# The schedule of a shared PSUM bank in a Flamingo block: projections moved apart, routing one step later

### What does this kernel compute?

```python
def ref(x, ctx, g_xattn, g_ffn, ...):          # x, ctx: 8 x 512 x 256
    x = x + tanh(g_xattn) * cross(layernorm(x), ctx, ctx)   # 16 heads of 16
    return x + tanh(g_ffn) * ffn(layernorm(x), ...)

def ffn(x, wq, wk, wv, wo, w_router, wg, wu, wd, g1, g2):
    h = x + attention(rmsnorm(x, g1))    # q, k, v projections, rotation of q and k, causal
    y = rmsnorm(h, g2)                   # scores, softmax, values, output projection wo
    topw, topi = top_k(softmax(y @ w_router), 2)            # 8 experts
    return h + sum over the two experts of topw * (silu(y @ wg) * (y @ wu)) @ wd
```

### What was edited?

The tables get new units and stages. In the regular steps the query projection of batch b moves from units 80 and 85 of step b-1 to 113 and 119, the key projection from 105 and 117 of step b-1 to 13 and 22 of step b, and the output projection from 60 and 66 to 91 and 97, with their transposes. The value projection stays within three units of its place. The transposes of the normalised rows, the router logits, the choice, the ranks and the places of batch b move from step b+1 to step b+2, and the scatter from step b+2 to b+3; the last batches have rows of their own. The pieces of the expert weights that GpSimd splits are dealt out otherwise among the stages. The logits now wait for the bank by its turn number. The store of one batch's base rows stands a little later in one step.

```diff
@@ -141,29 +141,36 @@
 BATCHES = range(B)
 REGULAR_OWN = range(1, LAST - 1)
 
-X_STATS = {b: at(b - 4, 68) if b > 2 else at(-1, 36) for b in range(2, B)}
-X_TURNS = {1: at(-1, 2, 6), 2: at(-1, 50, 54), 3: at(0, 44, 48), **{b: at(b - 3, 4, 8) for b in range(4, B)}}
-C_TURNS = {1: at(-1, 26, 30), 2: at(-1, 66, 70), 3: at(0, 52, 56), **{b: at(b - 3, 26, 30) for b in range(4, B)}}
-X1_SUMS = {b: at(b - 2, 118, 128) for b in BATCHES} | {0: at(-1, 112, 114), 1: at(0, 46, 48), LAST: at(LAST - 2, 112, 114)}
+X_STATS = {b: at(b - 4, 84) if b > 3 else at(-1, 68 if b == 3 else 36) for b in range(2, B)}
+X_TURNS = {1: at(-1, 2, 6), 2: at(-1, 50, 54), 3: at(0, 45, 50), **{b: at(b - 3, 4, 9) for b in range(4, B)}}
+C_TURNS = {1: at(-1, 26, 30), 2: at(-1, 66, 70), 3: at(0, 54, 58), **{b: at(b - 3, 27, 31) for b in range(4, B)}}
+X1_SUMS = {b: at(b - 2, 112, 116) for b in BATCHES} | {0: at(-1, 112, 114), 1: at(0, 46, 48), LAST: at(LAST - 2, 112, 114)}
 X1_ENDS = {b: at(b - 1, 4) for b in BATCHES} | {0: at(-1, 116), 1: at(0, 50), LAST: at(LAST - 2, 116)}
 HN1_ROWS = {b: at(b - 1, 20) for b in BATCHES} | {0: at(0, 0), 1: at(0, 60), LAST: at(LAST - 1, 0)}
-HN1_TURNS = {b: at(b - 1, 72, 76) for b in REGULAR_OWN} | {0: at(0, 4, 8), LAST - 1: at(LAST - 2, 44, 48), LAST: at(LAST - 1, 4, 8)}
-Q_HALVES = {b: at(b - 1, 80, 85) for b in REGULAR_OWN} | {0: at(0, 12, 17), LAST - 1: at(LAST - 2, 52, 57), LAST: at(LAST - 1, 12, 17)}
-K_HALVES = {b: at(b - 1, 105, 117) for b in REGULAR_OWN} | {0: at(0, 22, 27), LAST - 1: at(LAST - 2, 82, 87), LAST: at(LAST - 1, 22, 27)}
-V_HALVES = {b: at(b, 33, 38) for b in BATCHES} | {LAST - 1: at(LAST - 2, 118, 123), LAST: at(LAST - 1, 33, 38)}
-ATT_TURNS = {b: at(b + 1, 52, 56) for b in BATCHES} | {LAST - 3: at(LAST - 2, 62, 66), LAST - 1: at(LAST - 1, 114, 118), LAST: at(LAST, 48, 52)}
-WO_HALVES = {b: at(b + 1, 60, 66) for b in BATCHES} | {LAST - 3: at(LAST - 2, 70, 75), LAST - 1: at(LAST - 1, 122, 128), LAST: at(LAST, 56, 61)}
-H_SUMS = {b: at(b + 1, 63, 69) for b in BATCHES} | {LAST - 3: at(LAST - 2, 73, 78), LAST - 1: at(LAST - 1, 125, 131), LAST: at(LAST, 59, 64)}
-H_SQUARES = {b: at(b + 1, 71) for b in BATCHES} | {LAST - 3: at(LAST - 2, 80), LAST - 1: at(LAST, 5), LAST: at(LAST, 66)}
-HN2_TURNS = {b: at(b + 1, 90, 94) for b in BATCHES} | {LAST - 3: at(LAST - 2, 94, 98), LAST - 1: at(LAST, 18, 22), LAST: at(LAST, 78, 82)}
-LOGITS = {b: at(b + 1, 98) for b in BATCHES} | {LAST - 3: at(LAST - 2, 102), LAST - 1: at(LAST, 27), LAST: at(LAST, 87)}
-CHOICES = {b: at(b + 1, 100, 102, 104) for b in BATCHES} | {LAST - 3: at(LAST - 2, 104, 106, 108), LAST - 1: at(LAST, 29, 31, 33),
-                                                          LAST: at(LAST, 89, 91, 93)}
-RANKS = {b: at(b + 1, 110) for b in BATCHES} | {LAST - 2: at(LAST - 1, 107), LAST - 1: at(LAST, 36), LAST: at(LAST, 96)}
-PLACES = {b: at(b + 1, 113, 115, 122) for b in BATCHES} | {LAST - 2: at(LAST - 1, 109, 110, 112), LAST - 1: at(LAST, 39, 40, 41),
-                                                         LAST: at(LAST, 98, 99, 100)}
-
-XQ_STAGE = {b: stage(b - 4, 4) if b > 2 else stage(-1, 2) for b in range(2, B)}
+HN1_TURNS = {b: at(b - 1, 104, 108) for b in REGULAR_OWN} | {0: at(0, 4, 8), LAST - 1: at(LAST - 2, 47, 51), LAST: at(LAST - 1, 4, 8)}
+Q_HALVES = {b: at(b - 1, 113, 119) for b in REGULAR_OWN} | {0: at(0, 12, 17), LAST - 1: at(LAST - 2, 56, 61), LAST: at(LAST - 1, 12, 17)}
+K_HALVES = {b: at(b, 13, 22) for b in REGULAR_OWN} | {0: at(0, 22, 27), LAST - 1: at(LAST - 2, 72, 77), LAST: at(LAST - 1, 22, 27)}
+V_HALVES = {b: at(b, 35, 41) for b in BATCHES} | {0: at(0, 33, 39), LAST - 2: at(LAST - 2, 34, 38), LAST - 1: at(LAST - 2, 118, 123),
+                                                  LAST: at(LAST - 1, 45, 49)}
+ATT_TURNS = {b: at(b + 1, 78, 82) for b in BATCHES} | {LAST - 3: at(LAST - 2, 84, 89), LAST - 2: at(LAST - 1, 52, 57), LAST - 1: at(LAST - 1, 115, 119),
+                                                       LAST: at(LAST, 48, 52)}
+WO_HALVES = {b: at(b + 1, 91, 97) for b in BATCHES} | {LAST - 3: at(LAST - 2, 98, 104), LAST - 2: at(LAST - 1, 70, 75), LAST - 1: at(LAST - 1, 123, 129),
+                                                       LAST: at(LAST, 56, 61)}
+H_SUMS = {b: at(b + 1, 94, 100) for b in BATCHES} | {LAST - 3: at(LAST - 2, 101, 107), LAST - 2: at(LAST - 1, 73, 78), LAST - 1: at(LAST - 1, 126, 132),
+                                                     LAST: at(LAST, 59, 64)}
+H_SQUARES = {b: at(b + 1, 103) for b in BATCHES} | {LAST - 3: at(LAST - 2, 110), LAST - 2: at(LAST - 1, 80), LAST - 1: at(LAST, 6), LAST: at(LAST, 66)}
+HN2_TURNS = {b: at(b + 2, 64, 69) for b in BATCHES} | {LAST - 4: at(LAST - 2, 16, 28), LAST - 3: at(LAST - 1, 32, 36),
+                                                       LAST - 2: at(LAST - 1, 93, 97), LAST - 1: at(LAST, 18, 22), LAST: at(LAST, 78, 82)}
+LOGITS = {b: at(b + 2, 74) for b in BATCHES} | {LAST - 4: at(LAST - 2, 32), LAST - 3: at(LAST - 1, 41), LAST - 2: at(LAST - 1, 101),
+                                                LAST - 1: at(LAST, 27), LAST: at(LAST, 87)}
+CHOICES = {b: at(b + 2, 76, 78, 80) for b in BATCHES} | {LAST - 4: at(LAST - 2, 34, 36, 37), LAST - 3: at(LAST - 1, 43, 45, 47),
+                                                         LAST - 2: at(LAST - 1, 103, 104, 106), LAST - 1: at(LAST, 29, 31, 33), LAST: at(LAST, 89, 91, 93)}
+RANKS = {b: at(b + 2, 86) for b in BATCHES} | {LAST - 4: at(LAST - 2, 43), LAST - 3: at(LAST - 1, 60), LAST - 2: at(LAST - 1, 110),
+                                               LAST - 1: at(LAST, 36), LAST: at(LAST, 96)}
+PLACES = {b: at(b + 2, 88, 104, 107) for b in BATCHES} | {LAST - 4: at(LAST - 2, 45, 49, 52), LAST - 3: at(LAST - 1, 63, 65, 67),
+                                                          LAST - 2: at(LAST - 1, 112, 113, 116), LAST - 1: at(LAST, 39, 40, 41), LAST: at(LAST, 98, 99, 100)}
+
+XQ_STAGE = {b: stage(b - 4, 5) if b > 3 else stage(-1, 4 if b == 3 else 2) for b in range(2, B)}
 X_STAGE = {1: stage(-1, 0), 2: stage(-1, 4), **{b: stage(b - 3, 2 + (b == 3)) for b in range(3, B)}}
 C_STAGE = {1: stage(-1, 2), 2: stage(-1, 5), **{b: stage(b - 3, 3 + (b == 3)) for b in range(3, B)}}
 V_STAGE = {1: stage(-1, 1), **{b: stage(b - 3, 5) for b in range(2, B)}}
@@ -171,18 +178,21 @@
 ROTATE_STAGES = {b: (stage(b, 0), stage(b, 1), stage(b, 1), stage(b, 2)) for b in REGULAR_OWN} | \
     {b: (stage(i, s), stage(i, s), stage(i, s + 1), stage(i, s + 1)) for b, i, s in ((0, 0, 1), (LAST, LAST - 1, 1))} | \
     {LAST - 1: (stage(LAST - 2, 4), stage(LAST - 2, 4), stage(LAST - 2, 5), stage(LAST - 2, 6))}
-HN2_STAGE = {b: stage(b + 1, 4) for b in BATCHES} | {LAST - 3: stage(LAST - 2, 5), LAST - 1: stage(LAST, 0), LAST: stage(LAST, 4)}
-BASE_STAGE = {b: stage(b + 1, 5) for b in BATCHES} | {LAST - 1: stage(LAST, 1), LAST: stage(LAST + 1, 0)}
-SCATTER_STAGES = {b: (stage(b + 2, 5), stage(b + 2, 6)) for b in BATCHES} | \
-    {LAST - 4: (stage(LAST - 2, 2), stage(LAST - 2, 3)), LAST - 3: (stage(LAST - 1, 2), stage(LAST - 1, 4)),
-     LAST - 2: (stage(LAST - 1, 7), stage(LAST, 0)), LAST - 1: (stage(LAST, 3),) * 2, LAST: (stage(LAST, 7),) * 2}
-PIECES_IN_STEP = {-1: (0, 0, 1, 1, 1, 1, 1, 1), 0: (2, 0, 0, 0, 1, 2, 2, 2), LAST - 2: (0, 0, 2, 2, 0, 0, 2, 1),
-                  LAST - 1: (2, 0, 0, 2, 1, 2, 2, 1), LAST: (0,) * 8}
+HN2_STAGE = {b: stage(b + 1, 7) for b in BATCHES} | {LAST - 2: stage(LAST - 1, 5), LAST - 1: stage(LAST, 0), LAST: stage(LAST, 4)}
+BASE_STAGE = {b: stage(b + 1, 7) for b in BATCHES} | {LAST - 3: stage(LAST - 1, 0), LAST - 2: stage(LAST - 1, 6), LAST - 1: stage(LAST, 1),
+                                                      LAST: stage(LAST + 1, 0)}
+SCATTER_STAGES = {b: (stage(b + 3, 4), stage(b + 3, 5)) for b in BATCHES} | \
+    {LAST - 5: (stage(LAST - 2, 2), stage(LAST - 2, 3)), LAST - 4: (stage(LAST - 2, 7), stage(LAST - 1, 0)),
+     LAST - 3: (stage(LAST - 1, 4), stage(LAST - 1, 4)), LAST - 2: (stage(LAST - 1, 7), stage(LAST, 0)),
+     LAST - 1: (stage(LAST, 3),) * 2, LAST: (stage(LAST, 7),) * 2}
+PIECES_IN_STEP = {-1: (0, 0, 1, 1, 1, 1, 1, 1), 0: (2, 0, 0, 0, 1, 2, 2, 2), LAST - 2: (0, 0, 2, 2, 0, 1, 2, 0),
+                  LAST - 1: (0, 0, 0, 3, 2, 2, 2, 1), LAST: (0,) * 8}
+STEP_PIECES = (0, 0, 0, 1, 2, 1, 3, 1)
 
 
 def pieces_in(st):
 
-    count = lambda n: PIECES_IN_STEP.get(n // 8, (0, 0, 0, 2, 3, 2, 1, 0))[n % 8]
+    count = lambda n: PIECES_IN_STEP.get(n // 8, STEP_PIECES)[n % 8]
     done = sum(count(n) for n in range(stage(-1, 0), st))
     return range(done, done + count(st))
 
@@ -860,7 +870,7 @@
                     send_neg(step, 0)
                     if i + 3 < B:
                         load_ctx(i + 3)
-                    if i > 1:
+                    if 1 < i < LAST - 1:
                         send_base(i - 2)
                     if in_halves:
                         keep(own)
@@ -872,6 +882,8 @@
                     send_neg(step, 1)
                     if not in_halves:
```

(5 more changed lines are left out.)

### Where does the old version spend its time?

One profiled execution on the slowest core, in us unless ns is written; L12 is line 12 of the kernel. 1 busy time (PEld: TensorE's weight loads), 2 busy tenths in 40 slices (PEclk: granted clock), 3 DMA queues, 4 the chain that ended last, 5 costly groups with the idle time before them and its releaser, 6 DMA issues.

```text
span 1580.2 us, 31721 instructions
## 1 busy us (share of the span) xinstructions
PE 1439.8 (91%) x9439; PEld 885.4 (56%) x9439; DVE 973.7 (62%) x2329; ACT 778.6 (49%) x1782; POOL 881.9 (56%) x1147
## 2 busy tenths in 40 slices
PE   3999999999999999998999998855999999999997
PEld 1332334444444444444444555434999999999996
DVE  5888757657757756865866656224555555555553
ACT  1576665665665664674666555521333333333332
POOL 7475767974977976886779676533222222222122
PEclk9999999999999999999999999966999999999999
DMA  6656365473574564574563555246242554355220
GB/s 198 185 168 185 97 189 181 137 235 106 180 227 141 181 204 147 164 211 143 167 197 106 187 155 164 82 178 203 41 147 46 147 150 134 56 150 150 40 41 11
DMA packets 116518, 230.20 MB, mean 146 GB/s; under 512 B 20101, under 2 KB 82949, under 8 KB 114310
## 3 DMA queue, kind: packets, MB, share of 16 engines
q1 hardware_dynamic: 79378, 148.44, 30.8%
q0 software_dynamic: 26032, 69.82, 16.1%
q10 hardware_dynamic: 10948, 9.92, 2.4%
HBM read 135.10 MB, written 93.14 MB: 144 GB/s over the span
## 4 chain that ended last, share of the span: by engine, by line
PE 70%; DVE 9%; POOL 7%; issue 6%; ACT 3%; DMA 3%; SPq 1%; another core or an unknown queue 0%; ACTq 0%; POOLq 0%; DVEq 0%
PE pv_ps L1008 10%; PE pv_ps L713 9%; PE max_ps L689 9%; PE key_ps L689 9%; PE max_ps L970 9%; PE key_ps L987 8%; DVE neg L1296 4%; PE aux L1056 3%; PE aux L1047 3%; PE turn_ps L702 2%; PE aux L1040 2%; ACT probs L1179 2%; POOL rows_in L1703 1%; PE key_ps L990 1%; PE turn_ps L1033 1%
## 5 line engine op out<-in xcount | busy, mean ns | idle before, releaser
L1296 DVE TENSOR_REDUCE neg<-max_ps 128x1 f32<-128x512 f32 (+3 forms) x864 | 542.4, 665 | 281.2 <-PE max_ps L973 177.3
L1179 ACT ACTIVATE probs<-key_ps 128x512 f32<-128x512 f32 (+3 forms) x1024 | 499.7, 519 | 377.8 <-PE key_ps L990 179.2
L970 PE MATMUL max_ps<-k_stack,q_stack 96*128 96x512 bf16 (+3 forms) x1024 | 357.1, 353 | 30.5 <-DVE neg L1296 15.9
L987 PE MATMUL key_ps<-q_stack,k_stack 99*128 99x512 bf16 (+3 forms) x1024 | 352.5, 345 | 22.6 <-ACT probs L1179 14.7
L556 POOL DMA_INDIRECT out<-part,whose x71 | 110.2, 1552 | 377.2 <-DVE part L589 305.0
L970 PEld LDWEIGHTS max_ps<-k_stack,q_stack 96*128 96x128 bf16 x1024 | 101.3, 99 | 221.8 <-DVE neg L1296 121.2
L987 PEld LDWEIGHTS key_ps<-q_stack,k_stack 99*128 99x128 bf16 x1024 | 100.9, 99 | 121.3 <-ACT probs L1179 55.5
L713 PE MATMUL pv_ps<-weights,hidden_t 128*128 x1207 | 161.9, 288 | 1.4 <-DVE hidden_t L609 1.4
L689 PE MATMUL max_ps<-weights,rows_t 128*128 x642 | 153.5, 384 | 3.1 <-DVE rows_t L580 3.1
L689 PE MATMUL key_ps<-weights,rows_t 128*128 x636 | 150.2, 380 | 1.0 <-DVE rows_t L580 1.0
L713 PEld LDWEIGHTS pv_ps<-weights,hidden_t 128*128 128x128 f32 x1207 | 149.0, 191 | 1.7 <-issue 1.7
(11 more groups left out here) (213 smaller groups left out, 2109.5 us busy)
## 6 DMA issues: line engine op xcount, KB each, us to landing
w_split<-w_parts POOLq DMA_DIRECT2D x32, 704.0 KB, 6.2
weights<-w_split SPq DMA_DIRECT2D x8, 2816.0 KB
weights<-w_split SPq DMA_DIRECT2D x8, 1280.0 KB
rows<-rows_in ACTq DMA_DIRECT2D x71, 129.0 KB
w_split<-w_parts POOLq DMA_DIRECT2D x16, 512.0 KB, 3.9
kept_sb<-kept SPq DMA_DIRECT2D x16, 512.0 KB
parts_cross_k<-parts_k SPq DMA_DIRECT2D x48, 128.0 KB
parts_cross_q<-parts_q SPq DMA_DIRECT2D x48, 128.0 KB
```

The lines of the kernel that those rows point to most:

```text
L970: r = mm(ps[:, 0:keys], q_stack[g][0:KROWS, hd, qt * P:(qt + 1) * P], k_stack[g][0:KROWS, hd, 0:keys], start=True, stop=not own)
L987: r = mm(ps[:, q0:S], k_stack[g][0:KROWS + NEGROWS, hd, kt * P:(kt + 1) * P], q_stack[g][0:KROWS + NEGROWS, hd, q0:S], start=True, stop=no ...
L1179: act.activation(probs[:, kt % 2, hd, q0:S], key_ps[j % 2][:, q0:S], ACT.Exp).then_inc(m["exp_done"], 1)
L1296: v.tensor_reduce(neg[:, g % 2, hd - place_:hd + 1, qt], scores, op=ALU.max, axis=AX.X, negate=True).then_inc(m["max_red"], many)
```

### What were the times without the change?

| | us |
|---|---|
| time, median of 3 runs | 1582.99 (1582.34 to 1585.77) |
| the profiled execution, its own time | 1582.7 |
| its span in the trace | 1580.2 |
| PE busy in the span | 1439.8 (91%) |
| DVE (VectorE) busy | 973.7 (62%) |
| POOL (GpSimd) busy | 881.9 (56%) |
| ACT (ScalarE) busy | 778.6 (49%) |

### Faster or slower?

The edit cost 1.1% of the run time.

The changed kernel takes 1599.6 us (median of 7 runs, 1593.4 to 1606.0), the kernel before 1582.3 us (7 runs, 1576.5 to 1585.8). The ratio is 1.0111, with a 95% interval of 1.0086 to 1.0137: slower by about 17.6 us. The profiled execution of the changed kernel took 1602.6 us, with a span of 1599.3 us; that of the kernel before had 1580.2 us.

What follows compares the result with a forecast made beforehand. TensorE was taken to bound the regular attention steps, busy 133.4 to 134.9 of each 142 us. The terms, 4 us off plus 3 off minus 3 given back, made about 4 off 1583, so 1579 us, range 1570 to 1589 us.

Steps and rivals of the forecast that it cites:

- TensorE bounds the attention part: In regular attention steps TensorE is busy 133.4 to 134.9 of each 142 us; only the idle 7 to 9 can move.
- Wider gaps between the uses of the bank: At the query projection's reader (2.4 us wait) and output projection's sum (3.5 us), wider bank gaps save 3 to 5 us.
- Another deal of GpSimd's stages: In crowded GpSimd stages, TensorE's 9.1 us wait for the split of the negated maxima falls by a third, 3 us.
- The waits behind VectorE's reductions and behind the exponentials: TensorE's 15.9 us and 14.7 us of waits, spread over 37 waits each, stay for the most part.
- New collisions: Against the gain from changed GpSimd stages, new collisions give back perhaps 3 us.
- late stack load: Own keys' stack load comes late once in each of five regular steps, 2.3 us each: about 1594 us; no separate chance.

### Why was the prediction wrong?

The change made the kernel 1.11% slower (1.0086 to 1.0137), about 17.6 us, where 4 us less were forecast, with a range of 1570 to 1589 us.

The main cause is the order of GpSimd's work in step LAST-1 and not the spacing of the projections. The new tables put both halves of the scatter of batch LAST-3, and behind them a weight piece, ahead of the row normalisation of batch LAST-2: 17.3 us of GpSimd (964.1 to 981.3 us), while the squares that the normalisation needs were ready at 964.9 us. TensorE stood still for 11.9 us at the transpose of these rows. With the scatter of that one batch moved behind the normalisation and nothing else, the stall was 0.24 us and the kernel took 1.0049 times the one before: about 9.8 us of the 17.6 were that (4 to 15 us by the two intervals, an estimate). With only this order put into the kernel before, that one took 1.0088 times its own time, 13.9 us more, with a stall of 17.3 us.

Point by point:

- *TensorE bounds the attention part, and the change can only move its idle time.* Right. The number of matmuls is the same (9439), and of the 19.1 us between the profiled spans 14.9 are idle time in steps 0 to 6 of the attention part (steps are counted from 0; step 5 is LAST-2, step 6 is LAST-1).
- *Wider gaps between the uses of the bank are worth 3 to 5 us at most (4 in the sum).* Wrong. The wait for the reader of a query projection went from 2.4 to 2.2 us, that for the sum behind the output projection from 3.5 to 3.0 us. These waits could not be had: by step, the kernel before has them in step 0 (0.7 us) and in steps 5 to 7, at batches with table rows of their own, and none in steps 1 to 4, where the gaps were widened. And waits for the reader of a key projection came up at the transposes that now follow it, 4.8 us in six of them (four of 0.3 us in steps 1 to 4, and 2.3 and 1.4 us in steps 5 and 6), where the kernel before had 0.6 us in one, at a value projection. Where the use ahead of a transpose is three units away (13 and 16, in step LAST-2), the gap did not get wider.
- *Another deal of GpSimd's stages is worth 3 us.* Right in size: the wait for the split of the negated maxima fell from 9.1 to 5.2 us, and the fall is in steps 0 to 3 (6.1 to 2.4 us). No run changed the deal alone, so that the deal did it is argued and not shown. All of steps 0 to 3 idle 4.6 us less than before, and the six traces of the changed kernel and its variants agree on it, since the variants change only later steps: 25.6 to 26.0 us of idle time there, where the two traces with the old tables have 30.5 and 31.9 us. That this is near the 4 us that were forecast in all is luck, since the term of the gaps gave next to nothing.
- *The waits behind VectorE's reductions and behind the exponentials stay for the most part.* Right: 16.5 and 16.1 us, after 15.9 and 14.7 us.
- *New collisions cost perhaps 3 us.* This is the step that failed. Steps 4 to 6 idle 19.4 us more. No reason was given for the 3 us; all that stood there of GpSimd's room was how busy it is in a stretch (111 of 142 us), which says little: in the changed kernel it idled 10.0 us and then 5.3 us waiting for maxima, just ahead of the 17.3 us that made TensorE stand still. It has to be worked out by order, from the two tables and two rows: an indirect DMA takes about 1 us of GpSimd, a batch has eight of them, a weight piece takes 4.4 us, and the transpose comes 10 units, 8 us, behind the last square. That it now comes 10 units behind and not 16 is not what made the stall: in the kernel before, with its 16 units kept, the same order on GpSimd gave 17.3 us.
- *The strongest way to the other side is a late stack load, five times 2.3 us, to 1594 us.* It did not happen: that wait is there once, of 2.3 us before and 2.4 us after. Step LAST-1 with its two routings was named beside it, which is the right place, but it was given no price of its own.

What is left with the scatter moved is 0.49% (0.23 to 0.74), some 8 us. TensorE then idles 36.6 us in steps 4 to 6, where the kernel before had 27.1 us, against 4.9 us less in steps 0 to 3. In this execution step 4 idled 11.3 us at a granted clock of 0.96; with both weight pieces of stage 4 of step LAST-1 moved instead, whose program is the same there, it idled 7.0 us at 0.99, so some 4 us of it come and go with the execution. Step 5 is another matter: it idled 10.5 to 13.4 us in all six traces of the changed kernel and its variants, and 7.0 and 6.8 us in the two with the old tables. In the changed kernel a wait for the split of 2.9 us (1.1 us before) and one of 2.3 us for the reader of a key projection stand there. Three waits at close hand-overs of the bank in the last steps, of 2.3, 1.4 and 1.9 us (the first of them is that of step 5), belong to this by the trace, but with these transposes moved two units the ratio was 1.0060 (1.0041 to 1.0079), and a wait of 3.5 us came up at the key projection behind the first of them. So they are not shown to be the cause, and the remainder stays open.

### What carries over to other kernels?

A static schedule on an engine that works in program order is checked by sequence; its load over a long stretch does not tell. For every product that another engine waits for, add up what stands in the producer's program ahead of the product, from the last point where the producer itself has to wait or from the moment the inputs are ready, whichever is later, and compare that with the slack of the consumer. Then do the same for the next product: with the normalisation put ahead of scatter and piece, the 11.9 us stall was gone, but TensorE waited 6.1 us for the next split of the maxima. Do so first in the last steps, which have tables of their own and into which a shift by one step pushes work twice. A run that changes only the place of the suspected work, and another that puts the bad order into the good kernel, settle such a case quickly; how much of the loss it is takes more runs, since here the size was known only to 4 to 15 us.

### What did the runs show of the hardware?

Behind the stall TensorE ran at the lower clock for some us. The stretches of the changed kernel around it, in all engines' busy times (length, PE, PEld, DVE, ACT, POOL, granted clock, DMA share, GB/s):

```profile
972.50:984.70 12.20, 0.31 (x5) 0.13 (x3) 1.28 (x3) 0.28 (x1) 10.60 (x15) 0.55 0.35 124
984.70:988.50 3.80, 3.80 (x21) 2.03 (x22) 0.96 (x2) 0.34 (x2) 3.42 (x4) 0.50 0.00 0
988.50:992.00 3.50, 3.50 (x30) 2.45 (x29) 1.11 (x2) 2.16 (x5) 2.32 (x7) 0.67 0.84 308
992.00:998.00 6.00, 5.70 (x50) 3.56 (x48) 2.55 (x9) 3.79 (x8) 5.32 (x8) 1.00 0.83 227
```

The clock fell while TensorE stood still. It was 1.00 up to 972.5 us, and then (TensorE alone):

```profile
972.50:975.00 2.50, 0.28 (x4) 0.75 0.21 76
975.00:978.00 3.00, 0.00 (x0) 0.50 0.31 113
```

When TensorE began again, the granted clock was still 0.50, the lower of its two levels (1.2 GHz), for 3.8 us in which it was busy throughout, and it was back at 1.00 by 992 us. Matmuls that start from 984.7 us on show it: the one with 512 columns takes 0.64 us where it took 0.38 us at 972.2 us. The Trainium skill, "TensorE: Matmul & The Clock Gate", section "What's actually happening", says that the lower clock is the state at rest and that activity lifts it; the trace agrees (0.50 from 975 us on while idle, 0.50 just after, 1.00 from 992 to 1003 us).

From 984.7 to 992.0 us the clock lacked 3.8 x 0.50 + 3.5 x 0.33, an estimate of 3.1 us of work at full speed. No run shows that the stall cost more than its length for that. With the scatter moved, the stall was 11.7 us shorter and step LAST-1 9.8 us shorter, and TensorE's busy time there was 117.9 us without the stall and 116.7 us with it. In the kernel before, a stall of 17.3 us cost 13.9 us.

The clock also fell in step 4, and not in every execution. The changed kernel and its five variants, in which entries of the tables for later steps were changed, have one program in that step. It took 129.8, 130.2 and 130.1 us in three of the traces, at a granted clock of 0.96, and 122.4, 123.6 and 123.0 us in the other three, at 0.99 to 1.00. The changed kernel, and the same with both weight pieces of stage 4 of step LAST-1 moved to later stages, in this order (length, PE busy, granted clock, DMA share, GB/s):

```profile
623.15:752.96 129.81, 118.90 (x796) 0.96 0.55 166
```

```profile
626.40:749.41 123.01, 116.02 (x795) 0.99 0.56 172
```

In the longer one TensorE waited 1.5 us and 1.7 us for VectorE's reductions just before 722.5 and 727.0 us, and the clock fell after that (a stretch ahead of the fall and one in it); in the shorter one its longest wait for VectorE in the step was 0.7 us.

```profile
725.00:727.50 2.50, 0.77 (x12) 1.00 0.55 228
730.00:732.50 2.50, 2.50 (x10) 0.50 0.94 289
```

Why these waits come in some executions only is not shown. The seven runs of the changed kernel spread by 12.6 us (1593.4 to 1606.0 us), and the ten with the scatter moved lie in two groups, seven from 1583.7 to 1586.2 us and three from 1591.5 to 1595.0 us. So a difference of some 7 us in one step between two single traces tells nothing here. The 3.1 us more idle time of step 4 in the changed kernel are of that kind: in the second execution step 4 idled 7.0 us, and 7.8 us in the kernel before.

An indirect DMA of 128 rows held GpSimd for 0.96 to 1.08 us from start to end, so that a scatter of two halves took 12.8 us of it with its wait. The Trainium skill, "DMA: Bandwidth & Descriptors", section "SWDGE vs HWDGE vs iDMA", says that for DMAs issued from GpSimd one of its cores computes the descriptors in software, which is what such a row would be; this trace shows only that the engine's next instruction starts after it.
